# Weaving two threads of batches by a table of start times, step by step

**Profiler page.** One profiled execution on the slowest core, in us unless ns is written; L12 is line 12 of the kernel. 1 busy time (PEld: TensorE's weight loads), 2 busy tenths in 40 slices (PEclk: granted clock), 3 DMA queues, 4 the chain that ended last, 5 costly groups with the idle time before them and its releaser, 6 DMA issues.

```text
span 4110.7 us, 43879 instructions
## 1 busy us (share of the span) xinstructions
PE 3090.2 (75%) x16174; PEld 1576.0 (38%) x16174; DVE 2462.4 (60%) x4568; ACT 1673.9 (41%) x2458; POOL 678.4 (17%) x465
## 2 busy tenths in 40 slices
PE   4468758886698758896588857987489965897588
PEld 1124323543245423553235422453235532355145
DVE  5535866478555775558654775558755586533542
ACT  3315514454344524455144543445244551442141
POOL 2001201311022101312013010221013120121020
PEclk7569879997999889998899979998899988998696
DMA  2430183303741064301832036411643018321251
GB/s 87 51 106 1 41 137 104 96 0 80 117 136 45 23 95 134 112 14 42 138 116 83 1 89 111 140 38 27 103 129 107 13 42 138 120 76 38 59 179 53
DMA packets 332143, 330.82 MB, mean 80 GB/s; under 512 B 101449, under 2 KB 267145, under 8 KB 331657
## 3 DMA queue, kind: packets, MB, share of 16 engines
q1 hardware_dynamic: 331928, 328.01, 34.0%
HBM read 278.88 MB, written 47.78 MB: 79 GB/s over the span
## 4 chain that ended last, share of the span: by engine, by line
PE 52%; DVE 28%; DMA 5%; ACT 5%; SPq 5%; issue 4%; POOL 1%; ACTq 0%; DVEq 0%; POOLq 0%
DVE MX L1438 6%; PE PS L1638 6%; PE PS L1658 6%; PE PS L1662 5%; PE PS L1494 5%; DVE U L768 5%; PE PS L1502 5%; PE PS L950 3%; PE PS L1607 3%; DVE U L761 2%; DMA D<-e_scratch 2%; DVE XN L450 2%; PE PS L1618 1%; ACT D L1305 1%; SPq L598 1%
## 5 line engine op out<-in xcount | busy, mean ns | idle before, releaser
L1250 POOL TENSOR_TENSOR D<-D,GW 128x512 f32<-128x512 f32 x320 | 429.5, 1343 | 1486.6 <-ACT D L1324 1255.1
L654 ACT ACTIVATE U<-U 128x2048 f32<-128x2048 f32 x256 | 488.6, 1908 | 214.2 <-DVE U L768 141.5
L1480 DVE SCALAR_TENSOR_TENSOR D<-D,PS 128x512 f32<-128x512 f32 x336 | 229.0, 682 | 429.6 <-ACT D L1327 344.1
L1324 ACT ACTIVATE D<-PS 128x512 f32<-128x512 f32 x336 | 200.2, 596 | 591.7 <-PE PS L1658 591.4
L1662 PE MATMUL PS<-XT,WST 128*128 128x512 f32 (+1 forms) x672 | 367.7, 629 | 78.0 <-DVE D L1480 78.0
L1638 PE MATMUL PS<-WST,D 128*128 128x128 f32 (+1 forms) x2688 | 387.1, 289 | 44.6 <-DVE D L1485 43.9
L1638 PEld LDWEIGHTS PS<-WST,D 128*128 128x128 f32 (+1 forms) x2688 | 353.6, 200 | 172.3 <-DVE D L1485 102.0
L768 DVE SCALAR_TENSOR_TENSOR U<-PP,RD,QB 128x512 f32<-128x512 f32 x512 | 367.1, 780 | 29.7 <-ACT QB L651 29.0
L950 PE MATMUL PS<-U,resident 128*32 128x512 f32 x2048 | 312.2, 688 | 92.3 <-ACT U L654 91.9
L1438 DVE TENSOR_REDUCE MX<-PS 128x2 f32<-128x1024 f32 x256 | 292.8, 1218 | 141.0 <-PE PS L1585 141.0
L1658 PE MATMUL PS<-XT,WST 128*128 128x512 f32 (+1 forms) x672 | 371.7, 636 | 6.1 <-DMA WST<-in_pairs_dram 5.3
(11 more groups left out here) (350 smaller groups left out, 4094.3 us busy)
## 6 DMA issues: line engine op xcount, KB each, us to landing
GW<-gates_scratch SPq DMA_DIRECT2D x320, 256.0 KB, 4.2
WST<-in_pairs_dram SPq DMA_DIRECT2D x336, 192.0 KB, 2.3
U<-band_scratch SPq DMA_DIRECT2D x32, 1280.0 KB, 14.5
UU<-in_w_dram SPq DMA_DIRECT2D x64, 512.0 KB, 7.0
UU<-q_scratch SPq DMA_DIRECT2D x24, 384.0 KB
UU<-k_scratch SPq DMA_DIRECT2D x24, 384.0 KB
e_scratch<-D SPq DMA_DIRECT2D x8, 1024.0 KB, 6.0
D<-e_scratch SPq DMA_DIRECT2D x32, 256.0 KB, 11.2
```

The lines of the kernel that those rows point to most:

```text
L654: e.activation(ring(i), ring(i), ACT.Gelu).then_inc(S["act"], 1)
L1250: e.tensor_tensor(AV[:, n % 3, :], AV[:, n % 3, :], GW[:, p // 2 % GWS, p % 2, :], ALU.mult).then_inc(S["gated"], 1)
```

**Timings so far.**

| | us |
|---|---|
| median of 3 runs | 4112.48 |
| the profiled execution, and its span | 4112.52, 4110.7 |
| TensorE matmul busy | 3090.2 (75%) |
| VectorE busy | 2462.4 (60%) |
| ScalarE busy | 1673.9 (41%) |
| GpSimd busy | 678.4 (17%) |
| the chain that ended last | TensorE 52%, VectorE 28%, DMA 5%, ScalarE 5%, sync queue 5% |

**Task.**

```python
x = L0_attn_x                                  # (8, 512, 128)
# layer 0: a windowed attention over the last 32 positions (an MLP with gelu gives each
#          logit, softmax, banded sum of values, projection), and a top-2-of-8 LoRA
# layer 1: attention (8 local heads of all 512 rows, 8 global ones on compressed rows),
#          and a top-2-of-8 MLP of 128 -> 512 -> 128, all experts computed
# layer 2: linear attention (features relu(q), relu(k)), and top-4-of-16 gated experts
# layer 3: 16-head softmax attention, and top-8-of-64 gated experts with a shared one
# every layer: x = x + scale * f(x, attention, ffn) on layernorm(x)
...
```

**Change tried.** Every yield loses its time: a step is now only counted, and its time is looked up in a table by the name of the part and the number of the step. The turn is 429.40 us in place of 396.0. There are more steps: a yield stands ahead of almost every wait that could hold the queue, where before several waits shared one. Thread b's first TensorE step stands at 20.62 and its last at 446.24, so the end of one turn of b overlaps the start of the next turn of a; before, all of b's times lay between 0 and 392. Four waits are added on the thread two batches back, since a may now be queued ahead of b's end, and b's last tanh writes `SB` instead of `XN`.

```diff
+TURN = 429.40
+STARTS = {
+    "a_act": (
+        17.01, 17.53, 19.13, 19.89, 20.47, 23.70, 26.78, 31.85, 36.12, 38.54, 40.93, 43.33, 45.73, 55.57, 56.52, 57.13,
...
+    "b_pe": (
+        20.62, 21.59, 23.49, 24.44, 25.38, 26.82, 27.77, 28.74, 29.68, 30.63, 31.58, 32.53, 33.48, 34.43, 36.32, 37.29,
...
+        439.53, 439.53, 440.49, 441.44, 442.39, 442.39, 443.36, 444.31, 446.24,
...
         def thread(part, e, turn):
 
             for b in range(B):
-                for t in part(e, b):
-                    yield (b + turn) * TURN + t
-
+                for n, x in enumerate(part(e, b)):
+                    yield (b + turn) * TURN + STARTS[part.__name__][n]
...
-        TURN = 396.0
...
         def a_norm_act(e, b, l, t):
-            yield t + 5
+            yield
+            if l == 0 and b >= 2:
+                e.wait_ge(S["v2_ps"], at("v2_ps", b - 2, PAIRS))
             e.wait_ge(S["a_xt_ps"], at("a_xt_ps", b, l + 1))
...
             if b >= 2:
                 e.wait_ge(S["x_saved"], at("x_saved", b - 2, 16))
+                e.wait_ge(S["b_xn"], at("b_xn", b - 2, 2))
...
                     for h in range(2):
+                        yield
+                        if b >= 2:
+                            e.wait_ge(S["b_x"], at("b_x", b - 2, 3))
                         e.wait_ge(S["l0_ps"], at("l0_ps", b, 6 + h))
...
             e.wait_ge(S["f0_ps"], at("f0_ps", b, 4))
+            if b >= 2:
+                e.wait_ge(S["g_saved"], at("g_saved", b - 2, 16))
...
             for k, (own, hd, i) in enumerate(A_S2):
-                yield 318 + 0.8 * k + (4 if own == "G" else 0)
+                yield
...
                 if k % 4 == 1 and k >= 5 and k != 33:
+                    yield
                     weighted(k // 4 - 1)
...
-            yield 166
+            yield
             e.wait_ge(S["q_out3"], at("q_out3", b, 48))
             stack_in(e, QS3, 24, 0, 16, T, q3_dram, "stacked3")
+            yield
             e.wait_ge(S["k_out3"], at("k_out3", b, 80))
...
             for p in range(npair(l) + 1):
-                yield pair_at(l, p) + 1.1
+                yield
                 m, n = P if p < npair(l) else 64, first(l) + p
...
+                yield
                 if n >= 3:
                     e.wait_ge(S["av"], at("av", b, n - 2))
                 e.activation(SL[0:m, n % 3, :], PZ(0)[0:m, :], ACT.Tanh, scale=0.5).then_inc(S["sl"], 1)
...
-            e.activation(XN(b), GB(b), ACT.Tanh).then_inc(S["b_t"], 1)
+            e.activation(SB(b), GB(b), ACT.Tanh).then_inc(S["b_t"], 1)
```

More of the change, by code:

```diff
@@ L166, in laid_out @@
     return dict(x=w("L0_attn_x"), consts=packed(CONSTS + MASKS), resident=packed(RESIDENT), passing=packed(PASSING), last=packed(LAST), pairs=wst.reshape(PAIRS, P, 3 * P), w1=w1)
+TURN = 429.40
+STARTS = {
+    "a_act": (
[8 rows of a table added]
+    ),
+    "a_dve": (
[7 rows of a table added]
+    ),
+    "a_pe": (
[11 rows of a table added]
+    ),
+    "a_pool": (
+        1.73, 20.62, 260.86, 279.56,
+    ),
+    "a_sp": (
+        -65.19, 194.26, 200.28, 215.07, 216.68, 218.28, 219.88, 229.79, 234.93, 240.08, 245.50, 267.46, 291.58, 296.36, 298.16, 302.53,
+        309.09, 358.14,
+    ),
+    "b_act": (
[13 rows of a table added]
+    ),
+    "b_dve": (
[13 rows of a table added]
+    ),
+    "b_pe": (
[23 rows of a table added]
+    ),
+    "b_pool": (
[3 rows of a table added]
+    ),
+    "b_sp": (
[6 rows of a table added]
+    ),
+}
 PER = {
@@ L366, in weave @@
             ahead = [[next(p, None), k, p] for k, p in enumerate(programs)]
-            ahead = [x for x in ahead if x[0] is not None]
             while ahead:
@@ L642, in a_act @@
                 if i == 6:
-                    yield 38
+                    yield
                     for h in range(2):
+                        yield
                         e.wait_ge(S["l0_ps"], at("l0_ps", b, 8 + h))
@@ L664, in a_act @@
             for j in range(NT):
-                yield 178 + j
+                yield
                 if j == 0:
@@ L776, in a_dve @@
             while outs < 8:
-                yield 141 + outs / 2
+                yield
                 logit_out(*OUT_ORDER[outs])
                 outs += 1
-            yield 149
+            yield
             e.wait_ge(S["soft_act"], at("soft_act", b, 1))
@@ L919, in a_pe @@
             last.then_inc(S["l0_ps"], 1)
-            yield 9
+            yield
             for h in range(2):
+                yield
                 e.wait_ge(S["l0_sb"], at("l0_sb", b, h + 1))
@@ L937, in a_pe @@
                 if i == 6:
-                    yield 42
+                    yield
                     for h in range(2):
+                        yield
                         e.wait_ge(S["l0_sb"], at("l0_sb", b, 7 + h))
@@ L959, in a_pe @@
                 last.then_inc(S["soft_ps"], 1)
-            yield 158
+            yield
             for j in range(NT):
+                yield
                 e.wait_ge(S["soft_dve"], at("soft_dve", b, 2 + j))
@@ L981, in a_pe @@
             for j in range(NT):
-                yield 177 + j
+                yield
                 if j == 0:
@@ L991, in a_pe @@
             for j in range(NT):
-                yield 210 + 4 * j
+                yield
                 if j == 0:
@@ L1028, in a_pe @@
             for f in range(NF):
-                yield 254 + f
+                yield
                 if f == 0:
@@ L1098, in a_pe @@
                 if k % 4 == 1 and k >= 5 and k != 33:
+                    yield
                     weighted(k // 4 - 1)
                 if k == 31:
-                    yield 344.5
+                    yield
                     weighted(7)
-            yield 354
+            yield
             weighted(9)
-            yield 357
+            yield
             e.wait_ge(S["os"], at("os", b, 3))
@@ L1122, in b_norm_dve @@
         def b_norm_dve(e, b, l, t):
-            yield t
+            yield
             dve_stats(e, 1, X(b), "b_var", at("b_var", b, l - 1))
-            yield t + 2.7
+            yield
             e.wait_ge(S["b_rstd"], at("b_rstd", b, l - 1))
@@ L1206, in b_sp @@
                 gate_load(e, b, 3, q)
[L1207 to L1211, removed]
+            for x in range(E1):
+                yield
+                if x == 0:
+                    e.wait_ge(S["pv3"], at("pv3", b, 16))
+                    if b == B - 1:
+                        sp_before_final(e)
+                if b + 1 < B:
                     w1_load(e, b + 1, x)
-            else:
-                e.wait_ge(S["pv3"], at("pv3", b, 16))
-                sp_before_final(e)
             for p in range(PAIRS3):
-                yield pair_at(3, p) + 6.4
+                yield
                 if PAIRS2 + WS + p < PAIRS:
@@ L1254, in b_act @@
         def b_act(e, b):
-            if b > 0:
-                yield 1
-                e.wait_ge(S["n_saved"], at("n_saved", b - 1, 32))
             for x in range(E1):
                 for f in range(NF):
-                    yield f1_at(x) + 1.1 + 2.1 * f
+                    yield
+                    if b > 0 and x == 0 and f == 0:
+                        e.wait_ge(S["n_saved"], at("n_saved", b - 1, 32))
                     e.wait_ge(S["h1_ps"], at("h1_ps", b, NF * x + f + 1))
@@ L1331, in b_dve @@
         def b_dve(e, b):
-            yield 8.2
+            yield
             e.wait_ge(S["f1_ps"], at("f1_ps", b, 2))
@@ L1380, in b_dve @@
             yield from b_dve_pairs(e, b, 2)
-            yield 146
+            yield
             dve_sum(e, b, PAIRS2)
-            yield 148.5
+            yield
             e.wait_ge(S["b_t"], at("b_t", b, 2))
@@ L1421, in b_dve @@
             step(e, last)
-            yield 175
+            yield
             for j in range(NT):
@@ L1462, in b_dve_pairs @@
                 m, n = P if p < npair(l) else 64, first(l) + p
-                yield pair_at(l, p) + 2.2
+                yield
                 if l == 3 and p in (1, 4):
+                    yield
                     h = p // 4
@@ L1516, in b_pe @@
                     if x > 0:
+                        yield
                         down(x - 1, f)
                 if x == 0:
-                    yield 7.9
+                    yield
                     e.wait_ge(S["g1"], at("g1", b, 2))
@@ L1529, in b_pe @@
             for j in range(NT):
-                yield f1_at(E1) + 1 * j
+                yield
                 down(E1 - 1, j)
             yield from b_norm_pe(e, b, 2, 80)
-            yield 86
+            yield
             e.wait_ge(S["b_xt"], at("b_xt", b, 1))
@@ L1619, in b_pe @@
                 if k % 4 == 1 and k >= 5 and k != 33:
+                    yield
                     weighted(k // 4 - 1)
                 if k == 31 or k == 63:
-                    yield 225 + 0.8 * k + 2 * (k > 31) + 1.5
+                    yield
                     weighted(k // 4)
-            yield 280
+            yield
```

302 lines of the change are left out of this document (156 added, 146 removed), and 81 rows, old and new, of the table STARTS.

**Predicted.** The prediction took the order in which single engine queues meet both threads' waits as the bound, with TensorE busiest but not full. Seven joint turns at about 26 us give 182 us: 4112 - 182 = 3930 us, range 3780 to 4100.

**After the run.** Change in run time: -3.9%.

The changed kernel takes 3949.99 us (median of 4 runs, 3941.28 to 3953.56) against 4110.87 us for the kernel before on the same chip: a ratio of 0.9605, with a 95% interval of 0.9587 to 0.9622. That is 161 us or 3.9% less. The profiled execution took 3941.28 us.

What follows compares the result with a forecast made beforehand.

Steps and rivals of the forecast that it cites:

- That one joint turn is what counts: Turn with one batch in thread a, the previous in b: 478 us, TensorE busy 370.3, idle 107.7; seven such turns.
- that the busy time stays: TensorE in a joint turn: no instruction removed, same maths, so busy time stays near 370 us.
- That a bit over half of the 48.6 us planned a turn arrives, 26 us: Joint turn: table plans 429.4 us against 478; about 26 us of the 48.6 expected, 182 us over seven turns.
- the turns of one thread alone: First and last turns, where only one thread runs: claimed to change little.
- Why not all of the plan arrives: Table's step times: matmul pairs listed at 0.95 us, trace shows 1.02 to 1.12, so full 340 us not expected.
- The prediction's other reason, queue delays and DMA collisions: Table's step times throughout the turn leave nothing for queue delays or DMA collisions; no size of its own given.
- Where the idle time would go: Norms, skewed copy, row maxima: TensorE busy only 26.8 of 48, 16.6 of 46, 24.4 of 41 us.
- The rival, a boundary serialized by the new waits: Turn boundary: waits for the thread two batches back serialize it; 5 us lost a turn, 4150 us; slower 0.13.

**Why the prediction was right, and which step of it failed.**

**The main cause.** No work was removed; the order in which each engine's queue meets the waits of the two threads is the whole gain. With all added steps and waits but the old order the kernel took 4111.91 us, a ratio of 0.9995 to the kernel before, against 0.9605 for the change. The gain has two large parts. About 49 us come from the overlap of turns: with the turn of the table at 450 us and no overlap the kernel took 3999.26 us (0.9724). The other 112 us come from the order inside the turn. The order of its first stage, the eight experts of layer 1 beside the first gelu items, is worth about 17 us of it (some 5 to 29 by the intervals), measured without the overlap. The most sensitive place is the skewed copy of the attention logits. Putting its store and its load in SyncE's queue behind the stacks of layer 3, two numbers of the table, gave a ratio of 0.986: 105 us lost.

**That one joint turn is what counts (right), and that the busy time stays (not quite).** The prediction divided a turn of 478 us into 370 busy and 108 idle microseconds of TensorE and expected the 370 to stay. Afterwards a turn is 454 us with 379.7 busy. The 9 us more are not more work but matmuls at a lower clock: in the stretch of the row maxima TensorE was busy for 34.7 us at a granted clock of 0.61, and for 24.4 us at 1.00 before. The idle time fell by 33 us, so over a quarter of what was won there came back as busy time.

**That a bit over half of the 48.6 us planned a turn arrives, 26 us (right in size, by luck).** On average over five turns the layer 2 norms stood 478.6 us apart and now 453.0: 25.6 us less. The prediction did not work out the share of a half from anything, and the reason that it gave for it failed (next point). The six whole turns between the first and the last such norm beside thread a give 153.6 us. Of the other 17.6 nearly all lies between that last norm and the layer 2 norm of the last batch (437.6 us before, 420.3 after), so the turns of one thread alone changed little, as was said. Together they are the 171 us by which the profiled spans differ. The medians differ by 161, so 3930 was 20 us too low.

**Why not all of the plan arrives (this step failed).** The prediction said that the table's 0.95 us for a pair of matmuls is too short, since the trace shows 1.02 to 1.12. That reads overlapping instructions as if they stood end to end. At the full clock the starts are what count (TensorE of the changed kernel, in order of time):

```profile
2133.22 1.05 PE L1774 MATMUL PS<-WST,D 128*128 128x128 f32 x8
2134.11 1.02 PE L1797 MATMUL PS<-XT,WST 128*128 128x512 f32 x2
2134.97 1.02 PE L1801 MATMUL PS<-XT,WST 128*128 128x512 f32 x2
```

They are 0.86 to 0.89 us apart, so the table is not too short there. From the layer 1 norm to the next layer 2 norm, where nearly all such pairs stand, the turn measured is only 4.6 us longer than the plan (272.0 against 267.4). Of the 24.7 us between the plan and the measured turn, 11.0 lie between the norms of layers 2 and 3 (71.2 planned, 82.2 measured). Most of these come from one place, VectorE and GpSimd at the layer 2 norm:

```profile
2239.69 2.28 DVE L878 TENSOR_TENSOR U<-EP,QE 128x2048 f32<-128x2048 f32 x1
2242.88 7.53 DVE L558 TENSOR_SCALAR XN<-X,MV,RS 128x128 f32<-128x128 f32 x4 [0.91 <-POOL RS L562]
...
2239.86 2.99 POOL L562 TENSOR_TENSOR RS<-VE,half 128x4 f32<-128x4 f32 x1 [81.82 <-DVE VE L554]
2242.80 3.51 POOL L1367 MEMSET UU<- 128x4096 f32 x1
2246.25 3.51 POOL L1368 MEMSET UU<- 128x4096 f32 x1
...
2250.47 1.12 PE L1265 MATMUL PS<-consts,XN 128*128 128x128 f32 x4 [10.34 <-DVE XN L558]
```

The same four instructions of VectorE that take 1.11 us at the layer 3 norm take 7.53 here; one of them lasts 6.96 us, which is the time from the start of the first clearing of `UU` (2242.80) to the end of the second (2249.76). And the power takes 2.99 us instead of 1.01 beside a VectorE instruction that reads two tensors. From the power to TensorE's transposes it is 10.6 us; the table plans 3.35 (117.54 to 120.89). That is 7.3 us of the 11.0, and the kernel before pays nearly the same (9.1 us from power to transposes). The Trainium skill, "SBUF — State Buffer", section "Who interferes with whom", says that VectorE in a 2-port mode and GpSimd exclude each other for a whole instruction, that `tensor_scalar` can be of that kind, and that a VectorE instruction with two SBUF inputs contends with a GpSimd one that reads SBUF. The rows agree with both (7.53 us and 2.99 us). No run moved the clearings away, so this is read from the trace and not shown by an experiment. The prediction's other reason, queue delays and DMA collisions, is small where it can be read. TensorE waits 8.53 us a turn for the keys of layer 3, but the table has nearly all of that wait in it: it plans the first row maxima 34.4 us behind the layer 3 norm (188.72 to 223.11), and they came 35.8 behind it. Of the 5.9 us lost between that norm and the used band (72.1 planned, 78.0 measured), 1.2 are a wait for the load of the band.

**Where the idle time would go (half of it right).** The prediction named the stretch with the norms, the skewed copy and the row maxima. From the layer 2 norm to the layer 1 norm that follows the band, the turn lost 12.6 us of its 23.8. The other 11.2 went between the layer 1 norm and the next layer 2 norm, which the prediction took for nearly full (283.2 to 272.0 us). Nearly all of them are the overlap of turns, to which it gave no term of its own: without the overlap this stretch took 282.3 us.

The layer 3 norm to the used band went from 86.0 to 78.0 us; thread b gained less there, as its last row maximum ended 83.3 us behind the norm before and 79.7 after. But it takes two queues together. With SyncE alone in the table's order the kernel was only 0.2% faster (0.9979): the wait for the copy fell from 15.2 to 0.5 us and the one for the keys rose to 15.6. The copy waits in SyncE's queue for ScalarE's exponential, and whatever stands behind it waits too. The early exponential comes from VectorE's order. The Trainium skill, "DMA: Bandwidth & Descriptors", section "Anatomy of one DMA — SWDGE (gpsimd) path", notes that DMA engines do not wait on semaphores and that the wait is on the issuing sequencer. The trace agrees: with SyncE alone in the table's order the values for the stores of the stacks were ready at 1971.8 us, and the stores left at 1983.09, behind the copy.

Where the copy is late in the new order it costs more than its own wait. TensorE waited 19.56 us for it, where the changed kernel waits 8.53 for the keys, and 8.23 us instead of 1.23 for the load of the band, since the matmuls that read the band now stand amid the row maxima in its queue. That is 18.0 us together, and a turn was 17.9 us longer (470.9 against 453.0). Part of the copy's own worth is its transfer: its median from issue to landing was 11.2 us behind the loads of the stacks and 3.9 ahead of them.

**The rival, a boundary serialized by the new waits (did not happen).** It would have given 4150 us. Instead the boundary became shorter for thread a: from the last expert matmul to thread a's first projection of its next batch it was 9.6 us before and is 1.1 now; without the overlap it is 8.8. Only thread b's first upward matmul of the next batch comes a little later, 3.8 us behind the last expert matmul instead of 2.0.

What stays open: the parts are not independent. With the copy late inside the new order 105 us are lost, while SyncE's new order inside the old one of the other engines gives 9. So no sum of single parts gives the 161 us, and how the 112 us inside the turn divide among the other four queues was not tried.

**What to carry to other kernels.**

When two threads of work share in-order queues, take the order from start times that one consistent plan gives for all queues at once. Change one queue alone and the wait moves to the next transfer: 15.2 us for a copy became 15.6 us for the keys. Work that stands in a queue behind the reader of a late transfer waits with it: 8.23 us instead of 1.23 for the band. Let the plan run over the seam between two turns, so that the next turn's norm is done under the last turn's matmuls: this was 49 us of 161 here. A plan need not be exact (453 us a turn where 429 were planned), but a transfer that waits for a computation must not stand ahead of one that is ready.

**What the runs showed of the hardware that was not expected.**

The granted clock in the stretch of the row maxima was 1.00 before and 0.61 after, which are the full 2.4 GHz and a mix of the two levels: in the first 22 us of the stretch it was 0.50 (1.2 GHz), in the next 20 us 0.74. Their matmuls took 410 ns on average before and 536 after (part 5 of the two pages). The line of the kernel before:

```profile
L1585 PE MATMUL PS<-UU 128*128 128x512 bf16 x512 | 164.6, 410 | 135.3 <-DVE MX L1438 109.8
```

What TensorE did before the stretch does not tell the two apart. Behind the layer 3 norm it stood still for 8.3, 4.2 and 15.2 us in the kernel before, and for 10.0 and 8.5 us in the changed one. With only SyncE's queue in the table's order the waits were 8.3, 4.2, 0.5 and 15.6 us, nearly those of the kernel before, and yet the first 23 us of the maxima ran at 0.50. The reason stays open.

It was not free. VectorE sets the pace as long as the maxima follow each other: 28 of them took 31.77 us before (1.13 each) and 19 took 22.43 us after (1.18 each). But from the first to the last of the 32 it was 36.9 us before and is 42.8 now. VectorE stood still between them for 5.2 us instead of 0.4, in one place for 3.33 us: there TensorE waited 1.23 us for the band and then had 32 matmuls on it for 2.36 us, which at the full clock took 1.29. An estimate from these rows gives the clock some 3 of the 5.9 us: 0.05 us on each of 19 maxima, and 1.07 us on each of two such groups of band matmuls.
